# More places for split tiles and exponentials, output evacuated in mid-pair, and PV of a unit in one stretch in an attention block

## The chip, the core and the metric

The kernel runs on one core of one Trainium2 chip. Five engines work on their own instruction streams and meet at semaphores: TensorE (PE, with its weight loads PEld), VectorE (DVE), ScalarE (ACT), GpSimd (POOL) and SyncE (SP), which here only issues DMAs. The metric is the device time in microseconds, as the median of several runs; one run was profiled.

## What is computed

A group norm, the projections to q, k and v, attention with 8 heads over 1024 positions, the output projection and a residual, for a batch of 16 images of 512 channels and 32 x 32 pixels:

```
xn = group_norm(x, gamma, beta)                        # 32 groups, b=16, c=512, h=w=32
qkv = einsum('oc,bchw->bohw', qkv_w, xn) + qkv_b
q, k, v = split(qkv, 3, axis=1)                        # reshaped to (b, 8 heads, 64, 1024)
attn = softmax(einsum('bhdt,bhds->bhts', q, k) / 8, axis=-1)
h_attn = einsum('bhts,bhds->bhdt', attn, v)
return x + einsum('oc,bchw->bohw', proj_w, h_attn) + proj_b
```

Nearly every product is made from two parts, a high one (fp16, or fp32 rounded by the cast) and a low one that holds what the first leaves over, and three of the four partial products are added up in PSUM. So each matrix has a `_hi` and a `_lo` tile, and each probability tile is split too (`ps`, part 0 high and part 1 low).

## The kernel before

**Steps, pairs and units.** One step is one head's 128 query rows against all 1024 keys. Two neighbouring steps, the two heads of a pair of heads, are worked in one turn of a loop: `for k in range(0, STEPS, 2)`, with `p = k // 2`. An image has 64 steps, so 32 turns. K counts steps over all images, k within one. Four steps make a unit: 256 query rows of a pair of heads, and 16 units an image. Images 1 to 14 run in a hardware loop (`Fori`), the first and the last are written out.

**A step's way.** PE writes the scores (L879, 12 matmuls of 512 columns for a pair) into one of three places in PSUM. DVE takes the negated row maximum (`row_max`, L457). ACT takes the exponential into `prob`, with the row's sum (`exp`, L729). DVE makes the reciprocal (`recip`, L462 and L465). The high part `ps[..., 0, :]` is made by ACT for even steps (`high_even`, L735) and by POOL for odd ones (`high_odd`, L675). DVE makes the low part from `prob`, the reciprocal and the high part (`low`, L469). SP issues a DMA that transposes both parts into `pt` (`transposes`, L571). When all four steps of a unit have landed, PE multiplies by v (`prob_v`, L893) into `acc`; ACT makes `on_hi` from it (`out_high`, L740) and DVE `on_lo` (`out_low`, L476).

**The order in a turn k** is written out by hand, for each engine. DVE: `row_max` of K+2 and K+3, `recip` of K+2, `low` of K+1, `low` of K+2, `recip` of K+3, and in even p `out_low`. ACT: `exp` of K+2, `high_even` of K+2, in even p `out_high`, `exp` of K+3, then the evacuation of a projection's chunk (`evacuate`, L722). PE: the scores of K+2 and K+3 once `exp` of K is done, one half of a unit's `prob_v`, and one chunk of a projection (L851 for v, L863 for q, k and the output). POOL: the split of the last chunk into high and low (L655 to L668), then `high_odd` of K+3. SP: loads and stores of the residual, then the transposes of K+1 and K+2.

**Places.** `ps` has three (`k % RING`), `prob` two (`k % 2`). Since 64 is no multiple of three, the last step of an image (63) and the first of the next both use place 0 of `ps`, and of the scores. `staged_free` makes a writer of `ps` wait until the transpose of the step that used the place before has landed. `exp` of K waits for `low` of K-2, the last reader of its place in `prob`.

**PV in halves.** Unit u of an image has its first half in turn p = 2u + 3, behind a wait for `out_low` of the unit before (`s_on`), and its second half in the next turn; its `out_high` and `out_low` come in that second turn.

**Beside the steps.** The next image is loaded whole (2 MB, L532) at the start of an image, its statistics are taken by DVE in turns 3 to 11, its factors in turns 13 to 16 by chains of tiny instructions, and in turns 20 to 23 ACT writes `xn_hi` (L803) and POOL `xn_lo` (`x_low`, L644). POOL runs `x_low` ahead of `high_odd` of the same turn.

## Time and profile before

| | us |
|---|---|
| median of 3 runs | 3957.12 |
| lowest and highest | 3944.55, 3962.36 |
| the profiled execution | 3961.7 |
| its span, first to last instruction | 3959.9 |
| PE busy | 3161.6 |
| DVE busy | 3245.8 |
| ACT busy | 2361.3 |
| POOL busy | 1560.2 |

The profiled execution is 4.6 us above the median and 1.8 us longer than its span. Busy times are of the span; those of PE are modelled at their ends. In this document an *interval* is the time from the first `row_max` of one pair of steps to the first `row_max` of the next pair; interval 0 begins with the maximum of steps 0 and 1 of an image. DVE works interval i in its turn p = i - 1, interval 0 in turn 31 of the image before.

### The profile page before, as it was taken

To read this page: it belongs to the slowest core of one execution; us is meant where nothing else is said; L and a number is where in the kernel's file an instruction comes from. 1 tells how busy PE (TensorE), PEld (TensorE's weight loads), DVE (VectorE), ACT (ScalarE), POOL (GpSimd) and SP (SyncE) were. 2 spreads that over 40 slices of the span, in tenths; PEclk is the share of its full clock that TensorE was granted. 3 is DMA by queue.
4 is the path that set the end of the run, shared out by engine and by line. 5 is a ranking of instruction groups with operands and counts; after the bars stand their busy time and mean duration, and the time that the engine had idled before them with its cause. 6 is when DMAs were issued, how large, how long until landed. Compare 5 with 4: busy or idle time off the path is not lost.

```text
span 3959.9 us, 78374 instructions
## 1 busy us (share of the span) xinstructions
PE 3161.6 (80%) x26216; PEld 1997.3 (50%) x26216; DVE 3245.8 (82%) x5073; ACT 2361.3 (60%) x3513; POOL 1560.2 (39%) x1483
## 2 busy tenths in 40 slices
PE   4778888887888877888788787887888788787886
PEld 3545455554555545555454454544555455554653
DVE  7888879878797887978879788887988879788884
ACT  4665655656556565666656566565565655656663
POOL 2333343433334333344433434334343333434442
PEclk9999999999999999999999999999999999999998
DMA  2989899898998989989899898988989899998997
GB/s 71 175 149 170 165 165 168 161 167 165 166 161 165 167 167 165 170 157 178 164 166 172 166 164 166 168 169 169 166 163 171 168 161 165 165 170 168 157 192 151
DMA packets 2180403, 648.53 MB, mean 164 GB/s; under 512 B 2136640, under 2 KB 2136640, under 8 KB 2179904
## 3 DMA queue, kind: packets, MB, share of 16 engines
q1 hardware_dynamic: 2179904, 642.41, 87.9%
q8 instruction: 248, 4.06, 0.5%
q14 instruction: 251, 2.06, 0.2%
HBM read 71.84 MB, written 33.55 MB: 27 GB/s over the span
## 4 chain that ended last, share of the span: by engine, by line
DVE 28%; issue 24%; DMA 16%; ACT 13%; PE 11%; POOL 4%; SPq 3%; DVEq 0%; ACTq 0%; POOLq 0%
DMA pt<-ps 16%; DVE ps L469 10%; DVE small L457 9%; ACT prob L729 7%; ACT ps L735 5%; PE mix L863 3%; PE acc L893 3%; PE scores L879 3%; SPq L571 2%; DVE part L462 2%; POOL ps L675 2%; DVE rcp L465 2%; PE mix L851 1%; POOL hs L668 1%; DVE xstat L362 1%
## 5 line engine op out<-in xcount | busy, mean ns | idle before, releaser
L729 ACT ACTIVATE prob<-scores,small 128x1024 f32<-128x1024 f32 x1024 | 1138.6, 1112 | 1017.6 <-DVE small L457 852.6
L469 DVE SCALAR_TENSOR_TENSOR ps<-prob,rcp,ps 128x1024 f16<-128x1024 f32 x1024 | 1383.0, 1361 | 356.7 <-ACT ps L735 239.0
L675 POOL TENSOR_SCALAR ps<-prob,rcp 128x1024 f16<-128x1024 f32 x512 | 572.3, 1118 | 1974.9 <-DVE rcp L465 1677.3
L457 DVE TENSOR_REDUCE small<-scores 128x1 f32<-128x1024 f32 x1024 | 1202.1, 1215 | 101.6 <-PE scores L879 53.2
L893 PE MATMUL acc<-pt,v_hi 128*64 128x256 f16 x8192 | 785.2, 292 | 433.7 <-DVE on_lo L476 405.5
L735 ACT ACTIVATE ps<-prob,rcp 128x1024 f16<-128x1024 f32 x512 | 588.4, 1149 | 470.7 <-DMA pt<-ps 290.5
L893 PEld LDWEIGHTS acc<-pt,v_hi 128*64 128x64 f16 x8192 | 471.2, 116 | 633.8 <-issue 505.2
L893 PE MATMUL acc<-pt,v_lo 128*64 128x256 f16 x4096 | 627.9, 291 | 0.0
L879 PE MATMUL scores<-k_hi,q_hi 64*128 64x512 f32 x2048 | 469.5, 455 | 173.4 <-ACT prob L729 125.6
L879 PE MATMUL scores<-k_hi,q_lo 64*128 64x512 f32 x2048 | 415.5, 401 | 0.0
L722 ACT ACTIVATE fl<-mix,bias,inv 128x512 f32<-128x512 f32 x505 | 389.7, 772 | 43.0 <-PE mix L863 40.4
L879 PE MATMUL scores<-k_lo,q_hi 64*128 64x512 f32 x2048 | 413.7, 400 | 0.0
L879 PEld LDWEIGHTS scores<-k_hi,q_hi 64*128 64x128 f32 x2048 | 196.5, 188 | 396.6 <-issue 200.8
L863 PE MATMUL mix<-xn_hi,wt_hi 128*128 128x512 f16 x1016 | 284.4, 406 | 67.7 <-POOL xn_lo L644 37.2
L893 PEld LDWEIGHTS acc<-pt,v_lo 128*64 128x64 f16 x4096 | 273.1, 118 | 2.5
L863 PE MATMUL mix<-xn_lo,wt_hi 128*128 128x512 f16 x1016 | 273.0, 393 | 0.0
L863 PE MATMUL mix<-xn_hi,wt_lo 128*128 128x512 f16 x1016 | 267.3, 386 | 0.0
L644 POOL TENSOR_TENSOR xn_lo<-xs,xn_hi 128x1024 f16<-128x1024 f32 x64 | 137.9, 2155 | 287.5 <-ACT xn_hi L803 259.4
L462 DVE TENSOR_SCALAR part<-sums 128x1 f32<-128x1 f32 x1024 | 156.5, 153 | 113.7 <-ACT prob L729 17.6
L879 PEld LDWEIGHTS scores<-k_hi,q_lo 64*128 64x128 f32 x2048 | 198.8, 190 | 47.3
L879 PEld LDWEIGHTS scores<-k_lo,q_hi 64*128 64x128 f32 x2048 | 199.8, 191 | 23.5
L729 ACT ACTIVATION_READ_ACCUMULATOR prob<-scores,small 128x1 f32 x1024 | 197.9, 193 | 0.0
(108 smaller groups left out, 3430.5 us busy)
## 6 DMA issues: line engine op xcount, KB each, us to landing
xs<-in_x SPq DMA_DIRECT2D x16, 2048.0 KB, 8.2
hs<-in_x SPq DMA_DIRECT2D x128, 256.0 KB, 3.2
out<-hs SPq DMA_DIRECT2D x128, 256.0 KB, 2.3
pt<-ps SPq DMA_TRANSPOSE x1024, 4.5
pt<-in_L_conv_qkv_w SPq DMA_DIRECT2D x12, 256.0 KB, 2.6
pt<-in_L_conv_proj_w SPq DMA_DIRECT2D x4, 256.0 KB, 2.5
pt<-in_L_conv_gn_gamma SPq DMA_DIRECT2D x1, 256.0 KB, 3.7
pt<-in_L_conv_gn_beta SPq DMA_DIRECT2D x1, 256.0 KB, 4.5
```

Source lines behind the costliest of these rows:

```text
L457: dve.tensor_reduce(nmax[:, k % 4:k % 4 + 1], scores[:, k % RING, :], AX.X, ALU.max, negate=True).then_inc(s_max, 1)
L462: dve.tensor_scalar(part[:, k % 4:k % 4 + 1], sums[:, k % 4:k % 4 + 1], 1.0 / P_SCALE, None, ALU.mult).then_inc(s_part, 1)
L465: dve.reciprocal(rcp[:, k % 4:k % 4 + 1], part[:, k % 4:k % 4 + 1]).then_inc(s_rcp, 1)
L469: dve.scalar_tensor_tensor(out=ps[:, k % RING, 1, :], in0=prob[:, k % 2, :], scalar=rcp[:, k % 4:k % 4 + 1], in1=ps[:, k % RING, 0, :], op ...
L644: pool.tensor_tensor(xn_lo[:, c, :], xs[:, c, :], xn_hi[:, c, :], ALU.subtract).then_inc(s_xlo, 1)
L675: pool.tensor_scalar(ps[:, k % RING, 0, :], prob[:, 1, :], rcp[:, k % 4:k % 4 + 1], 1.0, ALU.mult, ALU.mult).then_inc(s_ph_odd, 1)
L722: act.activation(flat, mix[:] if bank is None else bank, ACT.Identity, scale=inv[:, t:t + 1], bias=bias[:, t:t + 1]).then_inc(s_ev, 1)
L729: act.activation(prob[:, k % 2, :], scores[:, k % RING, :], ACT.Exp, bias=nmax[:, k % 4:k % 4 + 1], scale=1.0, accum_out=sums[:, k % 4:k % ...
L735: act.activation(ps[:, k % RING, 0, :], prob[:, 0, :], ACT.Copy, scale=rcp[:, k % 4:k % 4 + 1]).then_inc(s_ph_even, 1)
L863: mm = pe.matmul(bank, WTT[w][:, c, t * P:(t + 1) * P], rhs, start=(e == 0), stop=(e == 11))
L879: mm = pe.matmul(scores[:, (k + head) % STEPS % RING, cols], qq[rows, p % 2, tile_], kk[rows, p % 2, cols], start=(n == 0), stop=(n == len ...
L893: mm = pe.matmul(acc[head * HD:(head + 1) * HD, 0, :], v[:, s, d:d + HD], pt[:, u % 2, head, part, s, :], start=(s == 0 and n == 0), stop= ...
```

## The change

Six things, with no instruction added or taken away in the steady state:

- `ps` gets four places, `k % 4`, so that step 63 and step 0 no longer share one; `staged_free` waits for the transpose of four steps earlier.
- `prob` gets three, with an exception for step 63 (`prob_slot`), so `exp` of K waits for `low` of K-3 in most steps, of K-4 for step 0 and of K-2 for steps 1 and 63 (`prob_user`).
- `on_hi` and `on_lo` shrink from 8 x 1024 to 6 x 1024 columns: the channel blocks 2 and 3 have one copy and no longer two (`on_part`). In a partition `ps` and `prob` grow by 4 KB each and the two `on` tiles shrink by 4 KB each.
- ACT's `out_high` comes ahead of `high_even` of its turn, and DVE's `out_low` between the two `low`.
- SP issues the transpose of K+1 ahead of the loads and stores of its turn.
- PE works a unit's PV whole, in odd p, and none in even p.

```diff
-        ps = sb("ps", [P, RING, 2, T], F16)
+        ps = sb("ps", [P, 4, 2, T], F16)
...
-        prob = sb("prob", [P, 2, T], F32)
-        on_hi = sb("on_hi", [P, 2 * CB * T], F16)
-        on_lo = sb("on_lo", [P, 2 * CB * T], F16)
+        prob = sb("prob", [P, RING, T], F32)
+        on_hi = sb("on_hi", [P, 6 * T], F16)
+        on_lo = sb("on_lo", [P, 6 * T], F16)
...
         def staged_free(engine, b, k):
 
-            first = isinstance(b, int) and b == 0
-            if k >= RING:
-                prev, unit = k - RING, UNITS * b + (k - RING) // 4
-            elif first:
+            if isinstance(b, int) and b == 0 and k < 4:
                 return
-            else:
-                prev = (STEPS - 1, STEPS - 3, STEPS - 2)[k]
-                unit = UNITS * b + prev // 4 - UNITS
-            engine.wait_ge(s_pt[prev % 4], 16 * (unit + 1))
+            engine.wait_ge(s_pt[k % 4], 16 * (UNITS * b + k // 4))
+
+        def prob_slot(k):
+
+            return 1 if k == STEPS - 1 else k % RING
+
+        def prob_user(k):
+
+            return {0: 4, 1: 2, STEPS - 1: 2}.get(k, RING)
+
+        def on_part(par, c, at, size):
+
+            if c < 2:
+                return bass.ds(par * (2 * T) + (c * T + at), size)
+            return slice((2 + c) * T + at, (2 + c) * T + at + size)
...
                     low(K + 1, k + 1, HALF_STEPS * b + k // 2 + 1)
+                    if p % 2 == 0 and not (first and p < 4):
+                        unit, u = unit_at(b, p - 1)
+                        out_low(unit, parity(b if p >= 4 else b + 1), u)
                     if more:
                         dve.wait_ge(s_rcp, K + 3)
                         low(K + 2, (k + 2) % STEPS, HALF_STEPS * b + k // 2 + 2)
                         recip(K + 3, (k + 3) % STEPS)
-                    if p % 2 == 0 and not (first and p < 4):
-                        unit, u = unit_at(b, p - 1)
-                        out_low(unit, parity(b if p >= 4 else b + 1), u)
...
                 for k in range(0, STEPS, 2):
                     p = k // 2
+                    transposes(b, k + 1)
                     if not first:
...
-                    transposes(b, k + 1)
                     if k + 2 < STEPS:
                         transposes(b, k + 2)
...
                 if ring_full:
-                    act.wait_ge(s_pl, K - 1)
-                act.activation(prob[:, k % 2, :], scores[:, k % RING, :], ACT.Exp, bias=nmax[:, k % 4:k % 4 + 1],
+                    act.wait_ge(s_pl, K - prob_user(k) + 1)
+                act.activation(prob[:, prob_slot(k), :], scores[:, k % RING, :], ACT.Exp, bias=nmax[:, k % 4:k % 4 + 1],
                                scale=1.0, accum_out=sums[:, k % 4:k % 4 + 1]).then_inc(s_exp, 1)
...
                     if more:
-                        exp(K + 2, (k + 2) % STEPS)
-                        high_even(b + (k + 2) // STEPS, (k + 2) % STEPS)
+                        exp(K + 2, (k + 2) % STEPS, not (first and k == 0))
                     if p % 2 == 0 and not (first and p < 4):
                         unit, u = unit_at(b, p - 1)
                         out_high(unit, parity(b if p >= 4 else b + 1), u)
                     if more:
+                        high_even(b + (k + 2) // STEPS, (k + 2) % STEPS)
                         exp(K + 3, (k + 3) % STEPS)
...
-            def prob_v(u, half):
-
-                for s in range(4 * half, 4 * half + 4):
+            def prob_v(u):
+
+                for s in range(ST):
...
                 def values(p):
-                    if first and p < 3:
+                    if p % 2 == 0 or first and p < 3:
                         return
...
-                    prob_v(u, 1 - p % 2)
+                    prob_v(u)
```

What stands in a row, first on ACT, in turns 24 and 25 of an image in the loop. `s_pt0` to `s_pt3` tell of landed transposes, of the steps with that number in their unit; `s_pv` tells of a finished PV. Before:

```order
L729 ACTIVATE prob,sums<-scores,small 128x1024 [waits s_pl,s_max]
L735 ACTIVATE ps<-prob,rcp 128x1024 [waits s_rcp,s_pt3]
L740 ACTIVATE on_hi<-acc 128x256 [waits s_pv]
L729 ACTIVATE prob,sums<-scores,small 128x1024 [waits s_pl,s_max]
L722 ACTIVATE fl<-mix,bias,inv 128x512 [waits s_chunk,s_split]
L729 ACTIVATE prob,sums<-scores,small 128x1024 [waits s_pl,s_max]
L735 ACTIVATE ps<-prob,rcp 128x1024 [waits s_rcp,s_pt1]
L729 ACTIVATE prob,sums<-scores,small 128x1024 [waits s_pl,s_max]
```

And now:

```order
L737 ACTIVATE prob,sums<-scores,small 128x1024 [waits s_pl,s_max]
L748 ACTIVATE on_hi<-acc 128x256 [waits s_pv]
L743 ACTIVATE ps<-prob,rcp 128x1024 [waits s_rcp,s_pt2]
L737 ACTIVATE prob,sums<-scores,small 128x1024 [waits s_pl,s_max]
L730 ACTIVATE fl<-mix,bias,inv 128x512 [waits s_chunk,s_split]
L737 ACTIVATE prob,sums<-scores,small 128x1024 [waits s_pl,s_max]
L743 ACTIVATE ps<-prob,rcp 128x1024 [waits s_rcp,s_pt0]
L737 ACTIVATE prob,sums<-scores,small 128x1024 [waits s_pl,s_max]
```

`out_high` has moved ahead of the even high part, and that one waits for the transpose of an even step four back (`s_pt2`, `s_pt0`) where it waited for that of an odd step three back.

Then PE, in turn 30 and in the first part of turn 31, the last of an image. Before:

```order
L879 MATMUL scores<-k_hi,q_lo 128x512 x2
L893 MATMUL acc<-pt,v_hi 64x256 x4
L893 MATMUL acc<-pt,v_lo 64x256 x2
L893 MATMUL acc<-pt,v_hi 64x256 x4
L893 MATMUL acc<-pt,v_lo 64x256 x2
L893 MATMUL acc<-pt,v_hi 64x256 x4
L893 MATMUL acc<-pt,v_lo 64x256 x2
L893 MATMUL acc<-pt,v_hi 64x256 x4
L893 MATMUL acc<-pt,v_lo 64x256 x2
L930 REGISTER_ALU
L851 MATMUL mix<-wt_hi,xn_hi 128x256 [waits s_ev]
```

And now:

```order
L887 MATMUL scores<-k_hi,q_lo 128x512 x2
L937 REGISTER_ALU
L859 MATMUL mix<-wt_hi,xn_hi 128x256 [waits s_ev]
L859 MATMUL mix<-wt_hi,xn_hi 128x256 x3
L859 MATMUL mix<-wt_lo,xn_hi 128x256 x4
L859 MATMUL mix<-wt_hi,xn_lo 128x256 x4
```

The even turn goes from its scores straight to its chunk; the odd turn has all 48 matmuls of a unit between the two.

Last DVE, in turn 30. Before:

```order
L469 SCALAR_TENSOR_TENSOR ps<-prob,rcp,ps 128x1024 [waits s_ph_odd]
L468 REGISTER_ALU [waits s_rcp]
L469 SCALAR_TENSOR_TENSOR ps<-prob,rcp,ps 128x1024 [waits s_ph_even]
L462 TENSOR_SCALAR part<-sums 128x1 [waits s_exp]
L465 RECIPROCAL rcp<-part 128x1 [waits s_part]
L474 REGISTER_ALU
L476 ISA [waits s_onh]
L476 SCALAR_TENSOR_TENSOR on_lo<-acc,on_hi 128x256
```

And now:

```order
L477 SCALAR_TENSOR_TENSOR ps<-prob,rcp,ps 128x1024 [waits s_ph_odd]
L482 REGISTER_ALU
L484 SCALAR_TENSOR_TENSOR on_lo<-acc,on_hi 128x256 [waits s_onh]
L476 REGISTER_ALU [waits s_rcp]
L477 SCALAR_TENSOR_TENSOR ps<-prob,rcp,ps 128x1024 [waits s_ph_even]
L470 TENSOR_SCALAR part<-sums 128x1 [waits s_exp]
L473 RECIPROCAL rcp<-part 128x1 [waits s_part]
```

`on_lo` stands between the two low parts, where it was the last of its turn.

## Rows read from the trace of the kernel before

**Rows 1.** Page, busy time and share of each engine.

```profile
PE 3161.6 (80%) x26216; PEld 1997.3 (50%) x26216; DVE 3245.8 (82%) x5073; ACT 2361.3 (60%) x3513; POOL 1560.2 (39%) x1483
```

**Rows 2.** Waits of the whole run: who for whom, total us, times, longest.

```profile
PE acc L893 <- DVE on_lo L476: 405.5, 207, 4.7
ACT ps L735 <- DMA pt<-ps: 290.5, 135, 7.0
...
DVE ps L469 <- ACT ps L735: 239.0, 141, 6.7
...
DVE ps L469 <- POOL ps L675: 97.3, 61, 1.9
```

**Rows 3.** The image loads' address instructions: count, duration, first and last start.

```profile
L532 SPq FUSED_REGOPS  x14: 43/43/48, 325.6 to 3475.0; - x14
```

**Rows 4.** Windows of image 8, intervals 0; 1-2; 3-11; 12-17; 18-19; 20; 22-25; 26-31.

```profile
core 0: us, PE busy (x) PEld busy (x) DVE busy (x) ACT busy (x) POOL busy (x), PEclk, DMA share, GB/s
2010.54:2025.77 15.23, 11.48 (x96) 7.67 (x96) 5.37 (x8) 4.12 (x6) 3.11 (x4) 0.89 0.67 108
2025.77:2040.66 14.89, 9.27 (x66) 5.70 (x68) 11.15 (x17) 8.26 (x13) 4.71 (x5) 0.89 1.10 247
2040.66:2099.78 59.12, 51.78 (x484) 35.08 (x480) 55.23 (x86) 39.12 (x60) 26.81 (x28) 1.00 1.00 170
2099.78:2149.17 49.39, 40.41 (x315) 24.21 (x312) 45.92 (x79) 25.97 (x39) 17.47 (x17) 0.90 0.89 170
2149.17:2161.28 12.11, 10.20 (x73) 5.49 (x72) 11.29 (x18) 9.86 (x15) 3.13 (x4) 0.99 0.69 148
2161.28:2169.16 7.88, 7.45 (x50) 3.89 (x52) 5.35 (x9) 4.93 (x7) 2.75 (x3) 0.78 1.10 177
...
2175.57:2210.83 35.26, 24.52 (x192) 14.59 (x192) 26.41 (x36) 22.06 (x31) 18.03 (x13) 0.95 0.76 164
2210.83:2250.20 39.37, 34.68 (x326) 23.92 (x328) 33.98 (x52) 25.86 (x39) 18.10 (x19) 1.00 1.04 167
```

**Rows 5.** Timeline at the seam of two images: start, us, what, idle before and releaser.

```profile
2019.48 1.15 ACT L735 ACTIVATE ps<-prob,rcp 128x1024 f16<-128x1024 f32 x1 [6.47 <-DMA pt<-ps]
...
2020.66 1.28 DVE L469 SCALAR_TENSOR_TENSOR ps<-prob,rcp,ps 128x1024 f16<-128x1024 f32 x1 [6.09 <-ACT ps L735]
...
2025.77 2.35 DVE L457 TENSOR_REDUCE small<-scores 128x1 f32<-128x1024 f32 x2 [3.56 <-issue]
...
2018.17 0.50 PE L879 MATMUL scores<-k_hi,q_hi 64*128 64x512 f32 x2 [3.51 <-issue]
```

**Rows 6.** Windows of PE alone: half a PV at either clock, scores, a v chunk.

```profile
2010.43:2011.95 1.52, 1.50 (x24) 1.23 (x24) 1.00 1.36 207
2019.75:2022.55 2.80, 2.77 (x24) 2.02 (x24) 0.50 0.04 9
...
2018.16:2019.84 1.68, 1.66 (x12) 1.09 (x12) 0.95 0.50 113
2142.26:2144.96 2.70, 2.69 (x12) 1.63 (x12) 0.56 0.60 161
...
2011.86:2014.67 2.81, 2.79 (x24) 2.27 (x24) 1.00 0.92 159
```

**Rows 7.** Timeline of turn 21, with `x_low`: POOL, ACT, DVE.

```profile
2177.60 2.13 POOL L644 TENSOR_TENSOR xn_lo<-xs,xn_hi 128x1024 f16<-128x1024 f32 x1 [5.20 <-ACT xn_hi L803]
2179.71 1.11 POOL L675 TENSOR_SCALAR ps<-prob,rcp 128x1024 f16<-128x1024 f32 x1
2180.80 1.28 POOL L668 TENSOR_TENSOR hs<-fl,hs 128x512 f32<-128x512 f32 x1
...
2183.26 1.11 ACT L729 ACTIVATE prob<-scores,small 128x1024 f32<-128x1024 f32 x1 [3.01 <-DVE ps L469]
...
2180.86 3.50 DVE L469 SCALAR_TENSOR_TENSOR ps<-prob,rcp,ps 128x1024 f16<-128x1024 f32 x2 [1.86 <-POOL ps L675]
```

**Rows 8.** Page, the DMA queue of the kernel: packets, MB, share.

```profile
q1 hardware_dynamic: 2179904, 642.41, 87.9%
```

More of the change, by code:

```diff
@@ L468, in low @@
                 dve.wait_ge(s_ph_odd if k % 2 else s_ph_even, highs)
-                dve.scalar_tensor_tensor(out=ps[:, k % RING, 1, :], in0=prob[:, k % 2, :], scalar=rcp[:, k % 4:k % 4 + 1],
-                                         in1=ps[:, k % RING, 0, :], op0=ALU.mult,
+                dve.scalar_tensor_tensor(out=ps[:, k % 4, 1, :], in0=prob[:, prob_slot(k), :], scalar=rcp[:, k % 4:k % 4 + 1],
+                                         in1=ps[:, k % 4, 0, :], op0=ALU.mult,
                                          op1=ALU.subtract).then_inc(s_pl, 1)
@@ L570, in transposes @@
                 dst = pt[:, k // 4 % 2, head].rearrange("p l s t -> p (l s) t")[:, :, tt * P:(tt + 1) * P]
-                sp.dma_start_transpose(out=dst, in_=ps[:, k % RING].rearrange("p l t -> p (l t)")).then_inc(s_pt[k % 4], 16)
+                sp.dma_start_transpose(out=dst, in_=ps[:, k % 4].rearrange("p l t -> p (l t)")).then_inc(s_pt[k % 4], 16)
             transposes(0, 0)
@@ L674, in high_odd @@
                 hold(pool)
-                pool.tensor_scalar(ps[:, k % RING, 0, :], prob[:, 1, :], rcp[:, k % 4:k % 4 + 1], 1.0,
+                pool.tensor_scalar(ps[:, k % 4, 0, :], prob[:, prob_slot(k), :], rcp[:, k % 4:k % 4 + 1], 1.0,
                                    ALU.mult, ALU.mult).then_inc(s_ph_odd, 1)
@@ L734, in high_even @@
                 act.wait_ge(s_rcp, STEPS * b + k + 1)
-                act.activation(ps[:, k % RING, 0, :], prob[:, 0, :], ACT.Copy,
+                act.activation(ps[:, k % 4, 0, :], prob[:, prob_slot(k), :], ACT.Copy,
                                scale=rcp[:, k % 4:k % 4 + 1]).then_inc(s_ph_even, 1)
@@ L861, in chunk_half @@
                     else:
-                        rhs = ON[a][:, bass.ds(par * (CB * T) + (c * T + h * HALF), HALF)]
+                        rhs = ON[a][:, on_part(par, c, h * HALF, HALF)]
                     mm = pe.matmul(bank, WTT[w][:, c, t * P:(t + 1) * P], rhs, start=(e == 0), stop=(e == 11))
@@ L895, in prob_v @@
                                            stop=(s == ST - 1 and n == 2))
-                if half:
-                    mm.then_inc(s_pv, 1)
+                mm.then_inc(s_pv, 1)
             transpose_weights(0)
@@ L938, in values @@
                 def values(p):
-                    if first and p < 3:
+                    if p % 2 == 0 or first and p < 3:
                         return
                     unit, u = unit_at(b, p)
-                    if p % 2:
-                        if not (first and u == 0):
-                            pe.wait_ge(s_on, unit)
-                        if p == NORM_AT and not last:
-                            pe.wait_ge(s_stat, STAT * (b + 1) + GROUP_OUT)
-                        if u == 0:
-                            pe.wait_ge(s_split, PRE if first else NCH * b)
-                        if u == 8:
-                            pe.wait_ge(s_split, number(b, 7) + 1)
-                        unit_ready(unit)
-                    prob_v(u, 1 - p % 2)
+                    if not (first and u == 0):
+                        pe.wait_ge(s_on, unit)
+                    if p == NORM_AT and not last:
+                        pe.wait_ge(s_stat, STAT * (b + 1) + GROUP_OUT)
+                    if u == 0:
+                        pe.wait_ge(s_split, PRE if first else NCH * b)
+                    if u == 8:
+                        pe.wait_ge(s_split, number(b, 7) + 1)
+                    unit_ready(unit)
+                    prob_v(u)
                 for k in range(0, STEPS, 2):
@@ L971, in _ @@
             end = UNITS * B
-            prob_v(UNITS - 2, 1)
             pe.wait_ge(s_on, end - 1)
             unit_ready(end - 1)
-            prob_v(UNITS - 1, 0)
-            prob_v(UNITS - 1, 1)
+            prob_v(UNITS - 1)
             pe.wait_ge(s_on, end)
```

2 lines of the change are left out of this document (1 added, 1 removed).

## The prediction

> **What bounds the kernel now.** I read the busy shares first: DVE is the busiest engine with 3245.8 us of 3959.9, so some 700 us of idle time lie on it, and PE's 3161.6 us are close behind [rows 1]. Then one image cut into stretches of intervals [rows 4], to see where that idle time is. In intervals 3 to 11, 18-19 and 26 to 31 DVE is busy for 55.23 of 59.12, 11.29 of 12.11 and 33.98 of 39.37 us: it nearly bounds them, at 6.57, 6.06 and 6.56 us an interval. In intervals 12 to 17 it is busy for 45.92 of 49.39, with the norm's small instructions. The idle time is in the rest: 9.9 of 15.23 us in interval 0, 3.7 of 14.89 in 1-2, 2.5 of 7.88 in 20, 8.9 of 35.26 in 22 to 25.
>
> The third view tells what DVE waits for there: 239.0 us in `low` for ScalarE's high part and 97.3 us for GpSimd's, and ScalarE in turn waits 290.5 us for transposes to land [rows 2]. At the seam of two images this is largest: the high part of step 0 waits 6.47 us for the transpose of step 63, which sits in the same place of `ps`, and `low` waits 6.09 us behind it [rows 5]. So the bound is DVE's work plus waits for a free place, and the change must be judged by what ends last once the place is there.
>
> **The seam: interval 0, 15.23 us.** With four places step 0 no longer waits for step 63, and DVE's 6.09 us go [rows 5]. Two things stay. DVE stands 3.56 us at the loop's jump, in front of the maximum of step 2, with nothing released by another engine, and PE stands 3.51 us at its own, in front of the scores of steps 2 and 3 [rows 5]. DVE alone would need 15.23 - 6.09 = 9.1 us. PE is later: from the end of the scores of steps 0 and 1, which starts the interval, it now has a whole PV of 2 x 1.50 (was 1.50), a v chunk of 2.79, the jump of 3.51 and scores of 1.66 [rows 5, 6], together 10.96, less some 0.1 of overlap: 10.9 us. That is what is late next. Saved: 15.23 - 10.9 = 4.3 us. The end from below is that the jump costs PE nothing where it idles less (7.4, so DVE's 9.1 holds), from above that the PV runs at the low clock (2 x 2.77, so 13.4).
>
> **Intervals 1 and 2, 14.89 us.** The load of 2 MB delays the transpose of step 1, for which step 4 waits now. In the change step 4 needs that of step 0, issued ahead of the load, and only step 5 needs the delayed one, whose high part is due some 5 us later. DVE's work is 11.15 us, and with the 0.4 us an interval that it idles even in the fast stretches ((59.12 - 55.23) / 9) it needs 12.0. PE has no lead after the jump: a chunk, scores, a PV, a chunk, scores, so 2.8 + 1.66 + 3.0 + 2.8 + 1.66 = 11.9 at full clock, and it stood at half clock for 2.80 us here [rows 6], which costs 1.4 more; their overlaps, 0.1 each, give 0.4 back. I take 12.9: saved 2.0, between 0 and 2.9.
>
> **Interval 20, 7.88 us.** Two residual loads stand in SP's queue ahead of a transpose, and the step three on waits for it. With a fourth place the wait is for the one before, and the transpose is also issued ahead of the loads. DVE's work of 5.35 and 0.4 of idle time remain: 5.8, saved 2.0.
>
> **Intervals 22 to 25, 35.26 us.** Here POOL's `x_low` takes 2.13 us, then `high_odd` 1.11 us, and `low` waits 1.86 us for that [rows 7]. `x_low` waits for `xn_hi`, which ACT writes at the end of its turn; and ACT had waited 3.01 us, in `exp` of K+3, for `low` of K+1 [rows 7]. That closes a ring in each turn: `low`, `exp`, evacuation, `xn_hi`, `x_low`, `high_odd`, `low`, 8.8 us an interval. With three places in `prob`, `exp` of K+3 waits for `low` of K, long done, and the ring opens: it now runs through the next maximum and takes two turns. Its members in order (in rows 5 and 7, and where these show none the page's means): two `low` 2.6, `recip` 0.4, a maximum 1.2, `exp` 1.3, `recip` 0.4, `high_even` 1.15, `exp` 1.3, evacuation 0.8, `xn_hi` 1.05, `x_low` 2.13, `high_odd` 1.11, and 0.5 of handing over: 13.9 us for two turns, 14.3 with `out_high` or `out_low`, so 7.15 an interval. Not all of this is paid off: the pair of `low` in rows 7 took 3.50 us where the one in rows 5 takes 1.28, since a POOL instruction with the same SBUF traffic was running from 2180.80 to 2182.08 and `low` started at 2180.86. I charge 0.75 an interval for it: 7.9, so 31.6 for the four. Saved 3.6, between 0 (another member waits instead) and 6.7 (7.15 an interval).
>
> The Trainium skill, SBUF — State Buffer, section "SBUF: two separate sides", says that a DVE instruction with two SBUF inputs and a GpSimd instruction that reads SBUF lock each other out for the whole instruction. The row above agrees, 3.50 us against twice 1.28. By that rule the 0.75 stays as long as both engines are this busy, which gives 31.6; without it the four intervals would come to 28.6.
>
> **The fast stretches.** In intervals 3-11 and 26-31 some waits for transposes and for PV remain. PV's first half waits for `out_low`, 405.5 us over the run, 207 times [rows 2]; `out_low` now comes in mid-turn and PV in the next turn, so this goes. It is mostly not on the path, since PE is ahead, but it is in 26-31, where PE with its late PV brings the scores late. Two intervals without statistics take 12.11 us in stretch 18-19, so six of them 36.4, plus 1.1 at the end, where the scores of step 0 wait for `exp` of step 63 as before: 37.5, saved 1.9. In 3 to 11 I take 0.5. In 12 to 17 DVE has its own work and nothing changes: 0, at most 0.5 either way. Moving `out_low` and `out_high` costs nothing: 0.36 us of ACT go into its idle time of 0.48 ahead of `high_even`, and the 0.42 us of DVE stand between two `low` while the second one's high part is being made. If that cover were gone it would be 0.4 us in every second interval, 3 to 6 us an image. PE's turns become uneven: 1.66 + 3.0 + 2.8 = 7.5 in odd p and 4.5 in even p, 12.0 for two against 12.1 of DVE, so this is just covered at full clock. On SP the transpose of an odd step passes the loads and stores of its turn; a store then stands ahead of the transpose of the even step, which is 1.3 us of `low` later, so at worst a few tenths.
>
> **Sum.** 4.3 + 2.0 + 2.0 + 3.6 + 1.9 + 0.5 = 14.3 us for this image. The images in the loop take (3475.0 - 325.6) / 13 = 242.3 us [rows 3], this one 239.7, and half of the 2.6 should be waits of the same kind: 15.6. There are 15 seams and nearly as many of the rest: 234 us. From the profiled 3961.7 that is 3728, and with the 4.6 us by which it lies over the median, **3723 us**. As a check, all waits in `low` are 336.3 us [rows 2], so the sum takes two thirds of them.
>
> **The rivals.**
>
> *DVE alone decides.* The seam costs 9.1 and intervals 1-2 12.2, and the POOL stretch 7.15 an interval: 1.8 + 0.7 + 3.0 = 5.5 us an image more, 82 in all, 3640 us. For it speaks that PE was never ahead of need there; against it the rows of the jump.
>
> *The transposes become the wait.* The queue's packets fill 87.9% of the span [rows 8], which is 3481 us, or 3.40 us for each of 1024 transposes, all traffic included. Stretch 18-19 moved about four in 12.11 us at a share of 0.69, so 2.1 each, and the share goes over 1 (1.10) in a window where packets wait for each other [rows 4], so the 3.40 is an upper end. If it holds, two steps take 6.8 us, and some 19 fast intervals grow by 0.45: 128 us back, 3850.
>
> *Half of it does nothing.* The seam is kept by the jumps and the POOL stretch by its other waits; only interval 20, 1-2 and the rest remain, 8 us an image: 3840 us.
>
> *Slower, by PE's long turn at half clock.* Half a PV took 2.77 us at half clock and scores 2.69, against 1.50 and 1.66 [rows 6]. An odd turn at half clock is 2.69 + 5.54 + 4.5 = 12.7 us, against an interval of 6.4 and a lead of PE of about 1.2: 5 us lost. PE now idles in one piece in even turns, up to 4 us in the slow stretches. There are 256 odd turns; from 234 / 5 = 47 in the fast stretches on the gain is gone, and one turn in three gives 3957 + 425 - 234 = 4150 us. Against it: the low clock was granted at a seam, in 12-17 and in 20 to 25, but the fast stretches show 1.00 and 0.99 [rows 4], and in the slow ones PE has a lead of 3 to 4 us.
>
> On that the Trainium skill, TensorE: Matmul & The Clock Gate, Part 1, says that a monitor sets the clock by how busy PE has been; the seam, 0.50 after an idle jump, agrees. By that rule the gathered idle time would cost clock, which is this rival; shorter idle time would give clock back.
>
> **How the numbers follow.** Chances: forecast 0.60; DVE alone 0.14; transposes 0.12; half of it 0.09; slower 0.05. The range goes from the DVE case, 3635, to the case of half, 3840; the transposes' case lies half in it. A difference under 0.5% can't be told from none here. Faster holds the first four cases but a few hundredths where two of them meet: 0.92; same 0.03; slower 0.05.
>
> **What would show it.** In the changed kernel's trace: no idle time of ACT's even high part for a transpose at the seam, and interval 0 of about 10.9 us that PE's scores end; interval 20 under 6 us; 22-25 of 7.9 us each with ACT's `exp` no longer waiting for `low`; no wait of PV for `on_lo`; DVE busy for 87% of the span. Wrong it would be if DVE's waits for PE's scores grew from near nothing to over 100 us, if POOL or ACT waited for transposes as long as before, or if the mean clock fell well under 0.94.

## The result and the profile after

The changed kernel takes 3657.65 us (median of 4 runs, 3652.89 to 3674.68) against 3952.6 for the one before beside it: a ratio of 0.9261, 95% interval 0.9222 to 0.9299. The forecast was 3723 us; the gain is 295 us where 234 were worked out.

The waits of the whole run are the first to read beside [rows 2]:

```profile
DVE small L465 <- PE scores L887: 215.3, 138, 7.3
...
DVE ps L477 <- POOL ps L683: 58.8, 44, 1.9
PE acc L901 <- DVE on_lo L484: 57.5, 110, 5.7
...
ACT ps L743 <- DMA pt<-ps: 13.8, 12, 2.3
POOL ps L683 <- DMA pt<-ps: 13.4, 3, 5.4
...
DVE ps L477 <- ACT ps L743: 9.4, 24, 1.4
```

ScalarE waits 13.8 us for landed transposes and not 290.5, `low` waits 68.2 us for high parts and not 336.3, PV waits 57.5 us for `on_lo` and not 405.5. One wait has grown, from 53.2 to 215.3 us: DVE's for PE's scores. (In the kernel before, another 47.2 us in front of the row maxima have no releaser that the profile shows, at the jumps; after the change 0.6.) Per image of the loop, DVE's waits in `low` fall from 21.1 to 3.9 us and those in front of the maxima grow from 6.5 to 14.4: what DVE waits for is now mostly PE. On the page DVE is busy for 87% of the span (3181.3 of 3673.0), PE for 84%, and the kernel's DMA queue shows 95.1%, still without anyone waiting for it much.

Where the time went within an image is told by the windows of image 8, in the same stretches as [rows 4] and with interval 21 between 20 and 22-25:

```profile
core 0: us, PE busy (x) PEld busy (x) DVE busy (x) ACT busy (x) POOL busy (x), PEclk, DMA share, GB/s
1862.52:1875.41 12.89, 8.55 (x84) 6.69 (x82) 5.46 (x9) 4.34 (x6) 3.83 (x6) 0.80 1.02 145
1875.41:1889.40 13.99, 13.99 (x98) 7.48 (x98) 11.03 (x17) 8.73 (x13) 4.83 (x5) 0.82 1.02 250
1889.40:1945.28 55.88, 51.98 (x486) 35.82 (x487) 53.71 (x86) 38.43 (x59) 25.27 (x28) 1.00 0.99 173
1945.28:1992.60 47.32, 39.82 (x323) 24.56 (x320) 43.41 (x80) 25.63 (x39) 18.82 (x17) 0.96 0.94 179
1992.60:2005.32 12.72, 9.05 (x41) 3.91 (x41) 11.25 (x19) 10.44 (x15) 3.75 (x5) 0.73 0.83 149
2005.32:2012.33 7.01, 7.01 (x73) 4.67 (x72) 5.37 (x8) 5.34 (x8) 3.33 (x5) 1.00 1.15 204
2012.33:2018.09 5.76, 5.26 (x43) 3.08 (x44) 5.55 (x10) 4.63 (x9) 1.80 (x2) 1.00 0.96 174
2018.09:2050.32 32.23, 25.06 (x188) 14.99 (x185) 26.48 (x36) 22.13 (x32) 18.11 (x12) 0.89 0.85 169
2050.32:2087.79 37.47, 33.83 (x322) 23.68 (x318) 33.51 (x53) 25.64 (x39) 18.49 (x20) 1.00 1.12 186
```

The last column is what the change saves on the mean over images 2 to 14, from the starts of the row maxima in both traces:

| intervals | before | forecast | after | saved, mean |
|---|---|---|---|---|
| 0 | 15.23 | 10.9 | 12.89 | 2.6 |
| 1-2 | 14.89 | 12.9 | 13.99 | 1.0 |
| 3-11 | 59.12 | 58.6 | 55.88 | 4.6 |
| 12-17 | 49.39 | 49.4 | 47.32 | 2.6 |
| 18-19 | 12.11 | 12.1 | 12.72 | -0.1 |
| 20 | 7.88 | 5.8 | 7.01 | 1.2 |
| 21 | 6.41 | 6.4 | 5.76 | 0.7 |
| 22-25 | 35.26 | 31.6 | 32.23 | 3.3 |
| 26-31 | 39.37 | 37.5 | 37.47 | 2.6 |

The stretches at the seam saved less than was forecast (3.2 for 6.3 us), intervals 3 to 17 more (5.3 for 0.5). The image as a whole saved 14.4 us where 14.3 were forecast, but it is not a typical one: it is the shortest of the loop before the change and one of the longest after it. Over all of them the starts of the image loads give

```profile
L540 SPq FUSED_REGOPS  x14: 43/43/48, 309.2 to 3215.6; - x14
```

so (3215.6 - 309.2) / 13 = 223.6 us an image, against 242.3 [rows 3]: 18.7 saved, where 15.6 were forecast.

### The profile page after: what moved, and what is told of

The parts are those of the page before. It is cut to its first block, busy times and chain, and to the rows that moved or that the text cites. A ratio compares the mean times of both kernels' runs of the same rounds, so it can differ in the third digit from the quotient of the medians.

```text
span 3673.0 us, 78023 instructions
## 1 busy us (share of the span) xinstructions
PE 3098.4 (84%) x26216; PEld 1999.4 (54%) x26216; DVE 3181.3 (87%) x5073; ACT 2346.1 (64%) x3513; POOL 1579.2 (43%) x1483
## 3 DMA queue, kind: packets, MB, share of 16 engines
q1 hardware_dynamic: 2179904, 642.41, 95.1%
## 4 chain that ended last, share of the span: by engine, by line
DVE 32%; issue 26%; PE 25%; ACT 8%; POOL 4%; SPq 2%; DMA 1%; POOLq 0%; DVEq 0%; ACTq 0%
DVE ps L477 12%; DVE small L465 10%; PE mix L871 9%; PE acc L901 7%; PE scores L887 7%; ACT prob L737 5%; ACT ps L743 3%; PE mix L859 2%; DVE part L470 2%; DVE on_lo L484 2%; SPq L579 2%; DVE rcp L473 2%; DVE xstat L410 1%; DMA pt<-ps 1%; POOL xn_lo L652 1%
## 5 line engine op out<-in xcount | busy, mean ns | idle before, releaser
L477 DVE SCALAR_TENSOR_TENSOR ps<-prob,rcp,ps 128x1024 f16<-128x1024 f32 x1024 | 1414.7, 1390 | 79.2 <-POOL ps L683 58.8
L465 DVE TENSOR_REDUCE small<-scores 128x1 f32<-128x1024 f32 x1024 | 1203.1, 1216 | 217.0 <-PE scores L887 215.3
L901 PE MATMUL acc<-pt,v_hi 128*64 128x256 f16 x8192 | 737.7, 284 | 117.4 <-DVE on_lo L484 57.5
L901 PEld LDWEIGHTS acc<-pt,v_hi 128*64 128x64 f16 x8192 | 494.5, 114 | 222.8 <-issue 124.8
L887 PE MATMUL scores<-k_lo,q_hi 64*128 64x512 f32 x2048 | 422.1, 406 | 27.8 <-issue 27.8
L887 PE MATMUL scores<-k_hi,q_lo 64*128 64x512 f32 x2048 | 423.1, 406 | 0.0
L871 PE MATMUL mix<-xn_lo,wt_hi 128*128 128x512 f16 x1016 | 280.5, 401 | 0.0
L871 PE MATMUL mix<-xn_hi,wt_lo 128*128 128x512 f16 x1016 | 277.0, 398 | 0.0
L676 POOL TENSOR_TENSOR hs<-fl,hs 128x512 f32<-128x512 f32 x128 | 178.6, 1395 | 160.4 <-DMA hs<-in_x 109.5
```

The lines of the kernel that those rows point to most:

```text
L465: dve.tensor_reduce(nmax[:, k % 4:k % 4 + 1], scores[:, k % RING, :], AX.X, ALU.max, negate=True).then_inc(s_max, 1)
L477: dve.scalar_tensor_tensor(out=ps[:, k % 4, 1, :], in0=prob[:, prob_slot(k), :], scalar=rcp[:, k % 4:k % 4 + 1], in1=ps[:, k % 4, 0, :], o ...
L676: pool.tensor_tensor(high, flat, high, ALU.add).then_inc(s_split, 1)
L871: mm = pe.matmul(bank, WTT[w][:, c, t * P:(t + 1) * P], rhs, start=(e == 0), stop=(e == 11))
L887: mm = pe.matmul(scores[:, (k + head) % STEPS % RING, cols], qq[rows, p % 2, tile_], kk[rows, p % 2, cols], start=(n == 0), stop=(n == len ...
L901: mm = pe.matmul(acc[head * HD:(head + 1) * HD, 0, :], v[:, s, d:d + HD], pt[:, u % 2, head, part, s, :], start=(s == 0 and n == 0), stop= ...
```

## The experiments

All are timed beside the kernel before, on the same chip, with 4 runs each; the ratio is to that kernel, with its 95% interval. In their traces the changed line numbers hold, unless a fence shows others. The kernel before took 3952.6 us beside the changed kernel and 3960 to 3967 beside the other runs, so a difference of two medians with the changed kernel among them can be off by some 10 us: 270 us are 256 by the ratios, 189 are 181, 84 are 72.

### Where `out_low` stands, and PV whole or in halves

`e1_outlow_last` puts one thing back:

```diff
                     low(K + 1, k + 1, HALF_STEPS * b + k // 2 + 1)
-                    if p % 2 == 0 and not (first and p < 4):
-                        unit, u = unit_at(b, p - 1)
-                        out_low(unit, parity(b if p >= 4 else b + 1), u)
                     if more:
...
                         recip(K + 3, (k + 3) % STEPS)
+                    if p % 2 == 0 and not (first and p < 4):
+                        unit, u = unit_at(b, p - 1)
+                        out_low(unit, parity(b if p >= 4 else b + 1), u)
```

> The changed kernel with one thing put back: out_low is DVE's last work of its turn again (out_high stays early). Theory A: out_low in mid-turn fills a wait of DVE, since the second low can't start before ScalarE's high part is done; intervals with out_low fell from 6.83 to 6.31 us while those without stayed near 6.2. Then this run loses about 0.4 us in each second interval where DVE is the bound, some 12 an image: 5 us an image, 80 us, so about 3735 us, and the intervals 5, 7, 9 and 11 go back to 6.7 us. Theory B: the place of out_low is worth nothing by itself and those intervals got shorter by the places or by PE's order: 3658 us, and they stay at 6.3.

Measured: 3927.58 us, 0.9907 (0.9882 to 0.9932). One instruction of 0.42 us, moved behind one of 1.3 us, takes back 270 of the 295 us, more than three times what theory A gave it. Its waits:

```profile
PE acc L901 <- DVE on_lo L484: 438.6, 199, 7.2
DVE small L465 <- PE scores L887: 437.1, 223, 7.6
```

Four intervals of its image 8 in a row (8 to 11), and the same four of the changed kernel's:

```profile
2035.72:2042.71 6.99, 6.99 (x85) 5.79 (x82) 5.94 (x10) 4.23 (x6) 3.10 (x5) 1.00 1.02 160
2042.71:2049.39 6.68, 4.45 (x40) 3.40 (x41) 6.31 (x10) 4.39 (x7) 2.50 (x3) 1.00 0.78 146
2049.39:2056.38 6.99, 6.99 (x85) 5.79 (x82) 5.95 (x10) 4.23 (x6) 3.15 (x5) 1.00 1.09 163
2056.38:2063.06 6.68, 4.43 (x28) 2.23 (x29) 6.31 (x11) 4.39 (x7) 2.50 (x3) 1.00 0.78 146
```

```profile
1907.85:1914.01 6.16, 5.79 (x61) 4.53 (x58) 5.86 (x10) 4.12 (x6) 2.83 (x4) 1.00 1.07 168
1914.01:1920.32 6.31, 5.76 (x66) 4.71 (x65) 6.10 (x11) 4.39 (x7) 2.83 (x4) 1.00 0.92 171
1920.32:1926.49 6.17, 5.79 (x61) 4.41 (x57) 5.87 (x11) 4.12 (x6) 2.83 (x4) 1.00 1.11 168
1926.49:1932.80 6.31, 5.76 (x54) 3.62 (x54) 6.10 (x11) 4.39 (x7) 2.82 (x4) 1.00 0.92 171
```

With `out_low` last PE is busy for the whole of every second interval (6.99 of 6.99) and for two thirds of the other (4.45 of 6.68). And the timeline shows how it comes to that: PE holds its PV until `on_lo` is written, then has PV, chunk and the next scores to do before DVE can go on. The second line is of the turn before; the maximum behind the PV shown, at 2056.38, waits 0.74 us in the same way.

```profile
2049.22 0.41 PE L901 MATMUL acc<-pt,v_hi 128*64 128x256 f16 x4 [2.23 <-DVE on_lo L484]
...
2042.71 2.35 DVE L465 TENSOR_REDUCE small<-scores 128x1 f32<-128x1024 f32 x2 [0.75 <-PE scores L887]
```

In intervals 9 and 11 the 6.31 of the changed kernel stand against 6.68. Of these 0.37 us DVE is busy for 0.2 more and idle for the rest; 0.7 to 0.8 in each other interval are the wait for late scores. So theory A has the first part and missed the larger one, and B is out. In the other stretches it is the same: over the images of the loop an image takes 16.6 us longer than in the changed kernel, 14.2 of them as DVE's waits in front of the maxima.

`e2_outs_last` puts `out_high` back behind `high_even` as well:

```diff
                     if more:
                         exp(K + 2, (k + 2) % STEPS, not (first and k == 0))
+                        high_even(b + (k + 2) // STEPS, (k + 2) % STEPS)
                     if p % 2 == 0 and not (first and p < 4):
                         unit, u = unit_at(b, p - 1)
                         out_high(unit, parity(b if p >= 4 else b + 1), u)
                     if more:
-                        high_even(b + (k + 2) // STEPS, (k + 2) % STEPS)
                         exp(K + 3, (k + 3) % STEPS)
```

> Both out_high on ScalarE and out_low on DVE stand where they stood before; places, SP's order and the whole PV stay as changed. Theory A (filled waits): the same loss as with out_low alone and 0.1 to 0.3 us more in each second interval, since out_high again delays the second exp: about 3760 us. Theory B: 3658 us, as if nothing had moved.

Measured: 4010.95 us, 1.0135 (1.0113 to 1.0158). That is 83 us more than with `out_low` alone moved back (256 turns, so 0.3 us each, the upper end of what was expected), and it is 1.35% slower than the kernel before, where theory A had some 3760 us. Four places for `ps`, three for `prob`, SP's new order and a whole PV are together a small loss without the two moves. The waits are 476.1 us of PV for `on_lo` and 468.5 us of DVE for scores.

`e4_halves` has the whole change but PV in halves, as before:

```diff
-            def prob_v(u):
+            def prob_v(u, half):
 
-                for s in range(ST):
+                for s in range(4 * half, 4 * half + 4):
```

> The changed kernel with a unit's PV in two halves in two turns again. Theory A (the whole PV helps, it frees pt a turn earlier for the transposes): SP waits for PE's PV again, some 300 us, but the fourth place hides most of that; 1 to 2 us an image lost, about 3680 us. Theory B (PE's uneven turns cost: DVE waits 215 us for scores in the changed kernel, 53 in the one before): that wait falls to under 100 us and the kernel gets faster, about 3600 us.

Measured: 3649.71 us, 0.9220 (0.9204 to 0.9235). It is 8 us under the changed kernel, with intervals that overlap: the whole PV gains nothing. DVE's wait for scores falls from 215.3 to 81.1 us (and 33.4 without a releaser shown) as B has it, but B's 58 us do not follow. On the mean over the images of the loop, intervals 0 to 2 take 3.9 us less than in the changed kernel and intervals 3 to 11 take 4.5 more, most of it in interval 3: 9.8 us, not 5.9, with 3.1 us of DVE waiting for a high part. POOL waits 109.3 us for transposes in the run, and SP 117.9 us for PE to be done with `pt`, which it never does in the changed kernel. That wait is the one theory A named, at a third of its size. So halves help at the seam and lose it again behind the image load.

`e10_halves_outlow_last` joins the two, PV in halves and `out_low` last.

> PV in halves and out_low last in its turn, all else as changed. With the whole PV the late out_low cost 270 us, because PE, which runs ahead, waited 439 us for it and then brought the scores late (DVE waited 437 us for them). Theory A (late out_low hurts through the length of PE's odd turn): with halves the odd turn is 1.5 us shorter, the late scores vanish and only DVE's own 0.5 us in each second interval remain: about 3650 + 100 = 3750 us. Theory B (the late out_low hurts by itself): as bad as with the whole PV, about 3920 us.

Measured: 3735.95 us, 0.9442 (0.9421 to 0.9463), within 14 us of theory A. Its PV waits for `on_lo` 275.2 us, its DVE for scores 118.0. The four corners:

| | `out_low` mid | `out_low` last |
|---|---|---|
| PV whole | 3657.65 (0.9261) | 3927.58 (0.9907) |
| PV in halves | 3649.71 (0.9220) | 3735.95 (0.9442) |

The place of `out_low` is worth 270 us with the whole PV and 86 with halves. The whole PV costs 8 us with an early `out_low` and 192 with a late one.

`e12_before_outs_mid` is the kernel before with only the two moves.

```diff
                     low(K + 1, k + 1, HALF_STEPS * b + k // 2 + 1)
+                    if p % 2 == 0 and not (first and p < 4):
+                        unit, u = unit_at(b, p - 1)
+                        out_low(unit, parity(b if p >= 4 else b + 1), u)
...
                         exp(K + 2, (k + 2) % STEPS)
-                        high_even(b + (k + 2) // STEPS, (k + 2) % STEPS)
...
                     if more:
+                        high_even(b + (k + 2) // STEPS, (k + 2) % STEPS)
                         exp(K + 3, (k + 3) % STEPS)
```

> The kernel before with nothing but out_high ahead of high_even and out_low between the two low. Theory A (a late out_low costs DVE 0.5 us in each second interval and keeps PE's PV late, with halves too: 86 us between the two kernels with halves): 60 to 100 us faster than before, about 3880 us, and the wait of PV for on_lo falls from 406 to under 100 us. Theory B (with three places and two for prob the waits for places decide and the order can't show): 3957 us within 20.

Measured: 3900.74 us, 0.9841 (0.9824 to 0.9858): 66 us, theory A at its lower end. The wait of PV for `on_lo` falls from 405.5 to 65.0 us. What is left are the places:

```profile
ACT ps L735 <- DMA pt<-ps: 340.2, 171, 8.3
...
DVE ps L469 <- ACT ps L735: 264.7, 149, 7.9
```

against 290.5 and 239.0 [rows 2]. DVE's waits in `low` grow with them, by 36 us in all (POOL's own wait for transposes falls, from 262.5 to 185.1). So with three places a part of what the moves give goes into waits for high parts. The gain itself, on the mean over images 2 to 14, is 1.9 us in intervals 3 to 11 and 2.3 us in 12 to 17, with 1.3 us lost in 22 to 25.

### The places

`e3_ps3`: three places for `ps` again, all else as changed.

```diff
-        ps = sb("ps", [P, 4, 2, T], F16)
+        ps = sb("ps", [P, RING, 2, T], F16)
```

> The changed kernel with three places for ps again, step 63 and step 0 in the same one. Theory A (the shared place cost the seam, and the gain there was cut because instructions arrive more slowly at the loop's jump while transposes are in flight): interval 0 goes from 12.5 back to about 15, ScalarE's high part at the seam waits some 6 us for a transpose, PE's first matmul after the jump waits about 3.5 us in one piece, and the later piece of 1.8 us is gone; with the waits in 1, 2 and 20 some 5 us an image: 3735 us. Theory B (the seam is bound by the jump whatever the places are): interval 0 stays at 12.5 and the time within 20 us of 3658.

Measured: 3846.92 us, 0.9717 (0.9700 to 0.9733). The fourth place is worth 189 us, and not the 77 of theory A. Intervals 0 and 1-2 of its image 8, with ScalarE at the seam:

```profile
1947.89:1963.29 15.40, 10.88 (x92) 7.18 (x91) 5.37 (x8) 4.12 (x6) 2.89 (x4) 0.84 0.74 102
1963.29:1976.96 13.67, 10.96 (x90) 6.33 (x88) 11.00 (x18) 8.28 (x13) 4.71 (x5) 0.93 1.03 267
```

```profile
1957.29 1.15 ACT L749 ACTIVATE ps<-prob,rcp 128x1024 f16<-128x1024 f32 x1 [6.93 <-DMA pt<-ps]
...
ACT ps L749 <- DMA pt<-ps: 356.8, 203, 7.9
```

The seam is back as A said, 15.4 us with a wait of 6.93. But that is under a third of it: 2.5 to 3 us of some 10.4 an image. Most of the rest lies in intervals 26 to 31 (4.4 us) and 3 to 11 (2.3 us); `low` again waits 1.1 to 1.5 us in intervals 12, 28 and 30. One point of A fell: PE's late instructions at the jump still come in two pieces (2.4 and 2.0 us in this image), so the second piece doesn't come from transposes that the fourth place lets fly.

`e5_prob2`: two places for `prob`, so `exp` of K waits for `low` of K-2.

```diff
-            return 1 if k == STEPS - 1 else k % RING
+            return k % 2
...
-            return {0: 4, 1: 2, STEPS - 1: 2}.get(k, RING)
+            return 2
```

> The changed kernel with two places for prob again, so exp of K waits for low of K-2. Theory A (the third place opens the ring through x_low, and now that out_low stands between the two low it also keeps the exponentials off DVE's turn): intervals 22 to 25 go from 32.1 back to 35 us and nothing else moves much, 3 us an image, about 3705 us. Theory B (the two maxima in a row already hold ScalarE back, 990 us of waits for the maximum in the changed kernel, so the third place is idle): within 15 us of 3658.

Measured: 3741.2 us, 0.9443 (0.9420 to 0.9466), 84 us more. ScalarE's `exp` waits for `low` again, and GpSimd's high part is waited for longer:

```profile
ACT prob L737 <- DVE ps L477: 227.5, 199, 3.0
...
DVE ps L477 <- POOL ps L683: 107.9, 64, 1.9
```

Intervals 22 to 25 take 36.7 us on the mean over the images of the loop, 32.1 in the changed kernel, and the rest of an image, taken together, is unchanged within 0.1: the ring through `x_low`, worth 4.6 us an image where the prediction had 3.6 and theory A 3.

### `x_low`, and SP's order

`e7_xlow_late` puts `x_low` behind `high_odd` in POOL's turn.

```diff
-                    if not last and 20 <= p < 20 + CB:
-                        x_low(b + 1, p - 20)
...
                     elif not last:
                         high_odd(b + 1, k + 3 - STEPS)
+                    if not last and 20 <= p < 20 + CB:
+                        x_low(b + 1, p - 20)
```

> The changed kernel with x_low behind high_odd in POOL's turn. Theory A (in intervals 22 to 25 low waits for high_odd, which stands behind x_low): the waits of 1.5 to 1.9 us there vanish and the four intervals fall from 32.1 to about 28 us, 4 us an image: 3600 us. Theory B (what costs there is that VectorE and GpSimd keep each other out, so moving x_low only shifts where it collides): less than 1 us an image, 3645 us.

Measured: 3656.31 us, 0.9235 (0.9219 to 0.9250): no difference. `low` waits no more, and yet intervals 22 to 25 take 31.70 us:

```profile
2004.42:2036.12 31.70, 23.93 (x180) 13.27 (x177) 27.23 (x35) 22.01 (x32) 22.94 (x14) 0.89 0.97 182
```

```profile
2029.80 1.89 PE L871 MATMUL mix<-xn_hi,wt_hi 128*128 128x512 f16 x4 [5.14 <-POOL xn_lo L652]
...
2036.12 2.35 DVE L465 TENSOR_REDUCE small<-scores 128x1 f32<-128x1024 f32 x2 [2.83 <-PE scores L887]
```

DVE's busy time in the four intervals grows from 26.48 to 27.23 us, which is theory B's collision at another place, but the larger part is a third cause, in neither theory: PE's first chunk from the new `xn` waits 5.14 us for the last `x_low`, and the scores behind it in PE's queue come 2.83 us late. The wait has only changed its place. How long DVE and POOL keep each other out shows in the changed kernel, in interval 22:

```profile
2025.77 2.12 POOL L652 TENSOR_TENSOR xn_lo<-xs,xn_hi 128x1024 f16<-128x1024 f32 x1 [0.96 <-ACT xn_hi L811]
...
2023.59 5.38 DVE L477 SCALAR_TENSOR_TENSOR ps<-prob,rcp,ps 128x1024 f16<-128x1024 f32 x2 [1.85 <-POOL ps L683]
```

Two `low`, 2.6 us elsewhere, take 5.38 beside a POOL instruction of 1.28 and one of 2.12, and the second `low` ends 1.1 us after the latter does.

`e6_sp_order` puts the transposes of the odd step behind the loads and stores again.

```diff
                     p = k // 2
-                    transposes(b, k + 1)
                     if not first:
...
+                    transposes(b, k + 1)
                     if k + 2 < STEPS:
                         transposes(b, k + 2)
```

> The changed kernel with SP's transposes of the odd step behind the loads and stores again. Theory A (with four places no one waits for a transpose that is a few us late): 3658 us within 10. Theory B (a store waits for POOL's residual and holds the transpose behind it; the wait of PE for the last transpose of a unit grows): 20 to 60 us slower.

Measured: 3677.69 us, 0.9262 (0.9235 to 0.9289), with runs from 3659.79 to 3696.37. The ratio is that of the changed kernel (0.9261), which is theory A; the medians are 20 us apart, which is the lower end of theory B. SP waits 96.3 us and not 22.7 for the residual, but ScalarE's and POOL's waits for transposes stay small (11.6 and 23.6 us). The order is worth 20 us at most, and these runs don't tell it from nothing.

### The jump

`e8_unroll2`, with the same for each engine:

```diff
-            with pe.Fori(1, B - 1) as b:
-                batch(b)
+            with pe.Fori(0, B // 2 - 1) as j:
+                batch(2 * j + 1)
+                batch(2 * j + 2)
```

> The changed kernel with two images in the body of the hardware loop, so 7 jumps and not 14; every other seam runs straight on. Theory A (the jump and the late instructions behind it hold PE at the seam, 4.2 us in two pieces): straight seams are 3 to 5 us shorter, 7 or 8 of them, so 25 to 40 us: about 3625 us. Theory B (instructions arrive late at the seam anyway, whatever the branch): 3658 us within 10, and each seam as long as now.

Measured: 3623.49 us, 0.9151 (0.9135 to 0.9167), 34 us faster, theory A. Two seams that follow each other, at a jump and straight on, each as interval 0 and intervals 1-2:

```profile
1611.26:1622.45 11.19, 7.42 (x84) 5.86 (x84) 5.46 (x8) 4.34 (x6) 3.22 (x5) 0.98 1.08 154
1622.45:1635.36 12.91, 12.91 (x98) 7.27 (x98) 11.03 (x17) 8.52 (x13) 4.40 (x5) 0.89 0.69 207
1837.07:1844.14 7.07, 7.07 (x85) 5.90 (x86) 5.46 (x8) 4.34 (x6) 1.75 (x3) 1.00 0.64 117
1844.14:1856.03 11.89, 11.40 (x97) 6.89 (x98) 11.14 (x18) 8.51 (x13) 4.63 (x5) 1.00 1.16 273
```

Without the jump interval 0 takes 7.07 us, all of it PE's work, and the clock stays at full (1.00). The jump adds 5.1 us for three intervals here; over all seams 18.9 to 19.2 stand against 24.1 to 26.4. The changed kernel has it too: its two seams without a jump back, into images 1 and 15, take 19.2 and 18.6 us for the three intervals, the others 25.0 to 26.9.

What comes late at a jump can be seen in two DMA queues of the kind `instruction`, in the changed kernel and then with two images in the body (packets, MB, share):

```profile
q8 instruction: 247, 4.05, 0.4%
q14 instruction: 251, 2.06, 0.2%
...
q8 instruction: 227, 3.72, 0.4%
q14 instruction: 235, 1.93, 0.1%
```

In the changed kernel's trace they start 10 or 11 transfers around each seam with a jump (from 4 us before interval 0 to 16 us behind its start) and 2 or 3 at the two without; with two images in the body it is 12 at a jump and 2 at a straight seam. At the seam of image 8 the queue q8 moves 16384 bytes from 1866.99 to 1868.66 us and again from 1871.14 to 1872.92, and PE's two gaps end 1.8 and 1.4 us after that, at 1870.46 and 1874.36. At all 13 jumps it is the same within 0.5 us. So the gaps look like waits for instructions; no run varies that alone, and it is not shown.

Seven images in the body, `e13_unroll7`, and the same with PV in halves, `e14_halves_unroll7`:

> The changed kernel with seven images in the body of the hardware loop, two jumps. Theory A (the jump costs what it cost in the run with two images in the body: intervals 0 to 2 took 18.9 us at straight seams and 24.1 to 26.4 at jumps, and a pair of images 440.4 against 447): 12 straight seams at 6.8 us, 80 us, about 3577 us. Theory B (a longer body loses the gain again, since its instructions have to be fetched all the same): about 3623 us, as with two images.

> The same with PV in halves. Theory A (halves and whole are worth the same, and the 8 us between them come from the jump, where the whole PV adds 1.5 us to PE's way): equal to the run with the whole PV, about 3577 us. Theory B (even turns of PE are better everywhere): 10 to 30 us faster than it, about 3555 us.

Measured: 3608.65 us, 0.9102 (0.9087 to 0.9117), and 3597.53 us, 0.9073 (0.9058 to 0.9088). The loop jumps back 13 times in the changed kernel, 6 times with two images in the body and once with seven. Each seam of `e13_unroll7` behaves as forecast (18.9 to 19.0 us straight in nearly all, 24.8 at the one jump), but only 49 of 80 us come out. Intervals 3 and 4 behind a straight seam take 7.3 us each, where they took 5.9 and 6.5 on the mean in the changed kernel, and in interval 3 ScalarE and POOL together wait 5.9 us an image for transposes, where it was 0.5. That the image load delays these transposes fits, but they are late behind the jumps of `e8_unroll2` too, and no run separates the two. The halves are ahead again, by 11 us, here with all four runs under all four of the whole PV, though the intervals of the ratios touch; whether they are better everywhere stays open. It is the fastest version here, 9.3% under the kernel before.

## Why the prediction was right, and where its terms were off

*What bounds the kernel.* Right: DVE's work with waits for places on it. All but 58 us of PV's wait for `on_lo` and nearly all waits for transposes went, and DVE is busy for 87% of the span, as forecast. But one of the prediction's own signs of being wrong came true: DVE's waits for PE's scores grew to 215.3 us, over twice the 100 that it named. PE was taken to be just covered, and it isn't.

*The sum.* That it comes out for image 8 (14.3 us forecast, 14.4 measured) is luck. The terms for intervals 0, 1-2, 20 and 22-25, with the 0.6 us that 18-19 lost, were 5.4 us too high; those for 3-11, 12-17 and 21 were 5.5 us too low. Most of the 61 us by which the whole run beat the forecast are from the other images: a mean one saves 18.7 us where 15.6 were put down, 47 us over 15 images.

*The seam.* The mechanism was right, the size wrong. The prediction named PE's way as next in line (10.9 us); PE is it, with 12.89. The step that failed is the price of the jump, taken as the one gap of 3.51 us [rows 5]. In the changed kernel there are two:

```profile
1870.46 0.79 PE L887 MATMUL scores<-k_hi,q_hi 64*128 64x512 f32 x2 [2.51 <-issue]
...
1874.36 0.80 PE L887 MATMUL scores<-k_lo,q_hi 64*128 64x512 f32 x2 [1.83 <-issue]
```

Together 4.34 us, and the matmuls between and behind them run at a lower clock, 0.80 and 0.82 in the first two windows. The terms of intervals 0 to 2 were 6.3 us an image, and 3.2 came in this one. With PV in halves interval 0 takes 10.7 us on the mean, without the jump 7.07 in most. The second piece is there with three places too, absent with halves, and gone with the jump; it ends 1.4 us after a transfer of the queue q8. Why halves escape it isn't settled.

*Intervals 22 to 25.* 31.6 forecast, 32.23 measured. The ring opened, and `e5_prob2` shows that it is the third place of `prob` that does it. The four are uneven, though: 11.08, 5.76, 8.21 and 7.18 us, not 7.9 each. Where 0.75 us an interval were charged for the two engines' mutual exclusion, 3 us in all, interval 22 alone takes 2.8. Here the rule of the Trainium skill (SBUF — State Buffer, "SBUF: two separate sides") agrees, with 5.38 us for the two `low`.

*Interval 20.* 5.8 forecast, 7.01 measured, with PE busy for all of it: a late PE turn where the prediction let DVE decide.

*The fast stretches.* The step that failed is "Moving `out_low` and `out_high` costs nothing". It was judged as a cost that needs cover, but the cover works both ways: an instruction that fills another's wait also leaves the place where it stood. In the kernel before, the two moves alone give 1.9 us in intervals 3 to 11 and 2.3 us in 12 to 17 (`e12_before_outs_mid`), where the prediction put down 0.5 for both stretches and all six changes. For 12 to 17 that is nearly the whole gain, since three places of `ps` leave this stretch as it is (`e3_ps3`: 47.01 and 46.99 us). And the prediction said of PV's 405.5 us of waiting that they are mostly not on the path; `e12_before_outs_mid` confirms that for the kernel before (66 us for both moves), but with a whole PV the place of `out_low` is worth 270 (`e1_outlow_last`).

*The fourth place* was put at the seam, 1-2 and 20. `e3_ps3` shows 189 us for it, two thirds of them elsewhere. That three places are too few in the fast stretches once DVE's turn is shorter fits these waits; it is a reading and not a test of its own. Such terms don't add: the two moves alone give 66 us, the fourth place 189 when it comes last, the third of `prob` 84, the place of `out_low` 270, and the whole is 295.

*The rivals.* The time is nearer to the rival in which DVE alone decides (3640 us, 18 off) than to the forecast (65 off), but that rival's conditions are not met: it had 9.1 us for interval 0 and 28.6 for 22 to 25, and 12.89 and 32.23 were measured. The transposes are no bound at a share of 95.1%. PE's long turn did not make the kernel slower, and the mean clock didn't fall (0.948, before 0.941). But a long turn can cost in another way, by a wait in front of it: with `out_low` late the whole PV costs 192 us more than PV in halves. That this was in the change's reach was missed.

## What to carry to other kernels

Price a move of a short instruction by who waits for it in front of what, not by its length: 0.42 us of DVE held back 3 us of PE's PV, and through the scores DVE itself. When several edits are made together, put each one back by itself in the finished kernel; the one that looks like tidying may carry the others. And at a ring's wrap, count whether its length divides the steps: 64 steps over three places put two neighbours in one.

## What the hardware showed that was not expected

A jump back of the hardware loop cost a seam 5 to 7.5 us with two images in the body and some 7.8 in the changed kernel, of which the trace of image 8 shows 2.51 and 1.83 us as gaps of PE that no engine ends, each ending 1.4 to 1.8 us after a transfer of an `instruction` queue. The straight seams had no such gaps, and the same instructions ran in 7.07 us and not 11.19. The mean clock was 0.948 to 0.960 in the runs of the changed kernel and 0.965 to 0.967 with two images in the body, but the fastest version had 0.954 to 0.959, so a higher mean clock isn't needed for the gain. And the DMA queue's share may stand at 95.1% of the span with ScalarE and GpSimd waiting 27 us together for transposes: in this kernel that share says little on how near a bound is.
